# Scaling the rotation tables on GpSimd four tiles at a time in the course of the attention

### What does this kernel compute?

```python
q = l2norm(q) * qs                       # qs, ksc: one scale per column, [64]
k = l2norm(k) * ksc
# rotary_xpos
q = q * cos * scale + rotate_half(q) * sin * scale
k = k * cos / scale + rotate_half(k) * sin / scale
...
sim = einsum('bhwid,bhwjd->bhwij', bq * 8, look_around(bk))
sim = where(mask, -max, sim)
out = einsum('bhwij,bhwjd->bhwid', softmax(sim), look_around(bv))
```

### What does the change do?

`scale_tables(t)` is split into `scale_cos(c)` and `scale_sin(c)`, which scale the tables of four tiles with one instruction (cosines, 128x512) and two instructions (sines, 128x256 each); the count of scaling instructions per layer goes from 48 to 12. Tiles 0 to 3 are scaled between the last staging copies. The tables of the later chunks of four are scaled behind the probabilities of tiles 0, 4 and 8 (cosines) and 1, 5 and 9 (sines). No scaling stands between the first two cosine products. The waits of both users are counted by chunk.

```diff
@@ -27,7 +27,7 @@
 CHUNKS = [(c, min(P, HID - c)) for c in range(0, HID, P)]
 GROUP = 512
 GROUPS = N // GROUP
-AHEAD = 5
+CHUNK = 4
 NEG = -3.0e38
 EPS = 1e-5
 
@@ -390,13 +390,19 @@
 
 
 
-                def scale_tables(t):
-                    row = bass.ds(t, 1)
-                    cos, sin = (scaled[:, c, :, row, :].rearrange("p s o d -> p s (o d)") for c in range(2))
-                    g.tensor_tensor(cos, cos, qkscale[:, l], ALU.mult).then_inc(s_scaled, 1)
+                def scale_cos(c):
+                    rows = slice(CHUNK * c, CHUNK * (c + 1))
+                    v = scaled[:, 0, :, rows, :]
+                    g.tensor_tensor(v, v, qkscale[:, l][:, :, None, :].to_broadcast([P, 2, CHUNK, DH]),
+                                    ALU.mult).then_inc(s_scaled, 1)
+
+                def scale_sin(c):
+                    rows = slice(CHUNK * c, CHUNK * (c + 1))
                     for h in range(2):
                         o, i = slice(32 * h, 32 * h + 32), slice(32 * (1 - h), 32 * (1 - h) + 32)
-                        g.tensor_tensor(sin[:, :, o], sin[:, :, o], qkscale[:, l, :, i], ALU.mult).then_inc(s_scaled, 1)
+                        v = scaled[:, 1, :, rows, o]
+                        g.tensor_tensor(v, v, qkscale[:, l, :, i][:, :, None, :].to_broadcast([P, 2, CHUNK, 32]),
+                                        ALU.mult).then_inc(s_scaled, 1)
                 stage_h(0, 0)
                 stage_h(1, 1)
                 stage_h(2, 0)
@@ -405,13 +411,15 @@
                 pool.wait_ge(s_tab, 64 * (l + 1))
                 for t in range(4):
                     stage_h(TILES - 4 + t, t % 2)
-                    if t < 3:
-                        scale_tables(t)
+                    if t == 0:
+                        scale_cos(0)
+                    if t == 1:
+                        scale_sin(0)
 
 
 
                 def front(t, T):
-                    pool.wait_ge(s_scaled, 3 * T + 3)
+                    pool.wait_ge(s_scaled, 3 * (TILES // CHUNK * l + t // CHUNK + 1))
                     pool.wait_ge(s_qn, T + 1)
                     after(pool, s_tt, 2 * T)
                     g.tensor_tensor(tc.rearrange("p (s h) d -> p s h d", s=2), qn.rearrange("p (s h) d -> p s h d", s=2),
@@ -420,7 +428,6 @@
 
                 for t in range(2):
                     front(t, TILES * l + t)
-                    scale_tables(t + 3)
 
                 def step(t, u):
                     T = TILES * l + t
@@ -431,8 +438,12 @@
                         after(pool, s_pt, 2 * T)
                         g.tensor_tensor(pr.rearrange("p (b k) -> p b k", b=8), sc[u].rearrange("p (b k) -> p b k", b=8),
                                         sinv[:, :, None].to_broadcast([P, 8, P]), ALU.mult).then_inc(s_pn, 1)
-                        if not (isinstance(t, int) and t + AHEAD >= TILES):
-                            scale_tables(t + AHEAD)
+                        c = t // CHUNK + 1
+                        if c < TILES // CHUNK:
+                            if t % CHUNK == 0:
+                                scale_cos(c)
+                            if t % CHUNK == 1:
+                                scale_sin(c)
                 each_tile(0, TILES, step)
 
                 if l + 1 < DEPTH:
@@ -1105,7 +1116,7 @@
                                     ALU.mult).then_inc(s_qn, 1)
 
                 def times_sin(t, T, u):
-                    dve.wait_ge(s_scaled, 3 * T + 3)
+                    dve.wait_ge(s_scaled, 3 * (TILES // CHUNK * l + t // CHUNK + 1))
                     dve.wait_ge(s_qn, T + 1)
                     after(dve, s_tt, 2 * (T - 1))
                     qh, th = (z.rearrange("p (s h) d -> p s h d", s=2) for z in (qn, ts[u]))
```

### What does the profiler show before the change?

How to read it: one execution, slowest core, us unless ns; L and a number is a source line. 1 busy time by engine, 2 the same in 40 slices (tenths; PEclk the granted TensorE clock), 3 DMA queues, 4 the chain that set the end, 5 groups by cost and what they waited for, 6 DMA issues and landing times. The chain is left out here.

```text
span 586.2 us, 11856 instructions
## 1 busy us (share of the span) xinstructions
PE 502.5 (86%) x4405; PEld 413.0 (70%) x4405; DVE 416.7 (71%) x694; ACT 338.7 (58%) x969; POOL 283.3 (48%) x270
## 2 busy tenths in 40 slices
PE   6598999997896899999995969966999999986842
PEld 3367788885685789999873747855899998855531
DVE  1445644547899888888834697997988889517697
ACT  2315333333894676667667547965766676676431
POOL 7721000000135699998652110246899997333340
PEclk9859999997997899999998998998999999997986
DMA  8400000005535022222273001330122222200002
GB/s 293 116 1 2 0 1 1 1 1 100 159 136 154 2 75 74 75 77 84 73 150 52 1 1 73 126 139 16 37 77 83 85 86 74 67 7 1 0 0 72
DMA packets 42181, 37.67 MB, mean 64 GB/s; under 512 B 21987, under 2 KB 28429, under 8 KB 42125
## 3 DMA queue, kind: packets, MB, share of 16 engines
q1 hardware_dynamic: 42124, 36.92, 21.8%
HBM read 27.47 MB, written 9.44 MB: 63 GB/s over the span
## 5 line engine op out<-in xcount | busy, mean ns | idle before, releaser
L842 ACT ACTIVATE big<-ps,smax 128x128 f32<-128x128 f32 x256 | 90.1, 377 | 71.5 <-DVE smax L1121 71.2
L417 POOL TENSOR_TENSOR big<-big,scaled 128x1024 f32<-128x1024 f32 x32 | 87.4, 2732 | 31.1 <-PE ps L614 17.9
L613 PE MATMUL ps<-ident,big 128*128 128x128 f32 x256 | 62.5, 289 | 11.4 <-DVE big L1114 9.4
L432 POOL TENSOR_TENSOR big<-big,sinv 128x1024 f32<-128x1024 f32 x32 | 60.6, 1895 | 21.7 <-DVE sinv L1127 15.4
L635 PEld LDWEIGHTS ps<-kring,qt 64*64 64x64 f32 x1024 | 58.7, 139 | 15.8 <-issue 12.7
L635 PE MATMUL ps<-kring,qt 64*64 64x128 f32 x1024 | 66.6, 282 | 1.6 <-ACT qt L833 1.4
L1121 DVE TENSOR_REDUCE smax<-ps 128x4 f32<-128x512 f32 x64 | 43.5, 688 | 27.4 <-PE ps L635 27.3
L842 ACT ACTIVATION_READ_ACCUMULATOR big<-ps,smax 128x1 f32 x256 | 55.2, 216 | 0.0
L1103 DVE TENSOR_TENSOR big<-qk_all,rn 128x1024 f32<-128x1024 f32 x32 | 51.9, 1622 | 0.8
L389 POOL CAST hs_hi<-x 128x128 fp32r<-128x128 f32 x16 | 4.7, 299 | 91.8 <-DVE x L994 61.8
L613 PEld LDWEIGHTS ps<-ident,big 128*128 128x128 f32 x256 | 37.4, 146 | 15.1 <-issue 10.9
(11 more groups left out here) (161 smaller groups left out, 1370.4 us busy)
## 6 DMA issues: line engine op xcount, KB each, us to landing
v_dram<-v_tmp SPq DMA_DIRECT2D x32, 256.0 KB, 2.0
vs<-v_dram SPq DMA_DIRECT2D x32, 256.0 KB, 2.9
vm<-v_dram SPq DMA_DIRECT2D x62, 128.0 KB, 3.1
scaled<-in_xpos SPq DMA_DIRECT2D x8, 512.0 KB, 7.1
qk_all<-in_rope SPq DMA_DIRECT2D x4, 512.0 KB, 7.8
wqkv<-in_w_qkv SPq DMA_DIRECT2D x2, 768.0 KB, 7.2
scaled<-in_x SPq DMA_DIRECT2D x4, 256.0 KB, 4.8
out<-qk_all SPq DMA_DIRECT2D x4, 256.0 KB, 2.3
```

Source lines behind the costliest of these rows:

```text
L417: g.tensor_tensor(tc.rearrange("p (s h) d -> p s h d", s=2), qn.rearrange("p (s h) d -> p s h d", s=2), scaled[:, 0, :, bass.ds(t, 1), :]. ...
L432: g.tensor_tensor(pr.rearrange("p (b k) -> p b k", b=8), sc[u].rearrange("p (b k) -> p b k", b=8), sinv[:, :, None].to_broadcast([P, 8, P] ...
L613: mm(ps[:, bank, P * g:P * (g + 1)], cos[:, c:c + P], ident[:], is_transpose=True, start=True, stop=False)
L842: act_fn(sc[u][:, P * c:P * (c + 1)], ps[:, 2 + c // 4, P * (c % 4):P * (c % 4 + 1)], ACT.Exp, bias=smax[:, c:c + 1], accum_out=ssum[:, c: ...
```

### How long did it take before?

| | |
|---|---|
| time, median of 3 (lowest, highest) | 586.54 us (585.15, 588.01) |
| the profiled execution's own time | 587.97 us |
| its span | 586.2 us |
| mean granted clock of TensorE | 0.937 |
| busy: PE, DVE, ACT, POOL | 502.5, 416.7, 338.7, 283.3 us |
| POOL, cosine products L417, x32 | 87.4 us, mean 2732 ns |
| POOL, probabilities L432, x32 | 60.6 us, mean 1895 ns |
| POOL, scaling cosines L396, x32 | 36.0 us, mean 1127 ns |
| POOL, scaling sines L399, x64 | 31.2 us, mean 508 ns |

### What happened to the run time?

The kernel now needs 1.2% more time.

The changed kernel takes 591.34 us (median of 4 runs, 589.76 to 595.48) against 585.85 us for the kernel before (median of 4, 581.15 to 588.01). The ratio of the two is 1.0119 with a 95% interval of 1.008 to 1.0158, so it is 0.8% to 1.6% slower, 7.0 us by the ratio and 5.5 us by the medians. The profiled execution took 592.21 us, with a span of 590.3 us and a mean granted clock of 0.937, as before.

A forecast was written before the change was run, and what follows sets the result against it. TensorE was taken to set the pace in attention. Colliding products (1.6 us) and cosine scalings (3.4 us), less 0.5 to 1 us gained ahead of the loop, gave +4 us: 590.5 us, range 585.5 to 595.5.

The forecast's parts named there:

- A term of 1.6 us: Attention loop: about 20 tiles at 0.08 us each, with the cosine product starting beside VectorE's sine products, 7.15 us per tile.
- TensorE sets the pace before: Attention stage of both layers: TensorE has no gaps where GpSimd is full, so no saved GpSimd time lies on the path.
- The 21 us forecast for that work: GpSimd's wide scalings: 1.28 us per cosine instruction, 0.7 us per half of the sines, about 21 us instead of 67.2 us.
- Some 0.5 to 1 us comes back ahead of the loop: Ahead of the first attention tiles, where two scalings go: a gain of 0.5 to 1 us.
- The cosine scaling holds VectorE up by 0.7 us in the later tiles: Four tiles: the 1.28 us scaling after the probabilities delays normalisation or sine products; 3.4 us with two tiles at 0.3 us.
- In the first tile of each layer 0.3 us: Two tiles: the long cosine scaling behind the probabilities delays VectorE by 0.3 us each, part of the 3.4 us.
- The sine scaling should cost nothing: Sine tiles of the attention loop: the scaling should push the cosine product behind the sine products again, at no cost.
- The other side: Not slower, if VectorE's lost time hides under TensorE's 7.07 us per tile: 586.0 us; within 0.5% had chance 0.38.
- The step that carried the forecast: Attention loop: VectorE and GpSimd seem to take turns; the sine pair takes 3.45 us with the cosine product beside it.

### Why the kernel became slower, and where the prediction was right and wrong

In this part a tile's time runs from its probabilities on GpSimd to the next ones; a cosine or sine tile is one whose probabilities are followed by the scaling of four tiles' cosines or sines, and a plain tile has no scaling.

The main cause: in the attention loop VectorE has 1.96 us of idle time in an undisturbed tile of 7.07 us (busy for 5.11 us), and the bunched scalings take more than that from it in the tiles where they stand. In a cosine tile the scaling (1.27 us) starts just ahead of VectorE's normalisation, which takes 2.34 us instead of 1.23 us, and the late cosine product then gets between the two sine products, 3.12 us instead of 1.28 us: 2.95 us lost, and the tile takes 8.04 us. In a sine tile the sine products wait 0.72 us on the count of the scaling that they need, and then take 3.45 us: 2.89 us lost, 7.95 us. The loss less the idle time would be 0.99 and 0.93 us; measured are 0.98 and 0.89 us over a plain tile of 7.06 us. Behind VectorE the score maxima, the exponentials and with them TensorE come late. With all scaling moved out of the loop and the same wide instructions the kernel took 583.38 us, ratio 0.9956 (0.9923 to 0.9989), and no tile of the middle took more than 7.20 us. With only the wide cosines left in the loop, their tiles took 8.04 and 8.05 us again and the kernel 589.58 us. With the narrow instructions of before, but four tiles' worth bunched in the same places, it took 598.77 us; spread over all tiles, as before the change, they left every tile of the middle at 7.06 to 7.09 us. So it is the bunch in the loop that costs, and not the width. VectorE's idle time isn't the only limit: in the cosine tile with the narrow bunch (7.71 us) VectorE lost 0.63 us only, and GpSimd was busy for all 7.71 us.

The prediction said 590.5 us, and 591.34 us were measured. That is closer than its steps deserve. It added +4 us to 586.5 us; measured are +5.5 us by the medians, +7.0 us by the ratio and +7.8 us in the stretches that the change touches. A term of 1.6 us was not there, one of about 5.2 us (six sine tiles) was missing, and one was about 0.5 us too small; the first offsets a part of the others, and 585.85 us instead of 586.5 us for the kernel before brings the time itself nearer still. Point by point:

- TensorE sets the pace before, so GpSimd's saved time gives nothing in the loop. Right. GpSimd's work on the tables fell from 67.2 to 27.5 us, its total by 39 us, and the plain tiles went from 7.08 to 7.06 us. The 21 us forecast for that work are its undisturbed cost: 21.9 us with all scaling out of the loop, where a sine instruction takes 741 ns (0.7 us were estimated) instead of 1100 ns.
- Some 0.5 to 1 us comes back ahead of the loop. Right in kind; 1.2 us came back in the two layers.
- Most tiles, about 20, run in a mode where the cosine product falls on the sine products, at 0.08 us each, 1.6 us. Wrong: that step read two tiles at the end of the loop before (7.15 us, sine products 3.45 us) as a lasting state. After the change the first of two plain tiles still has the collision (sine products 3.37 us) and the second has not (1.28 us), and the two take 14.1 us together, 7.06 to 7.07 us each. With no scaling in the loop the tiles of the middle take 7.06 to 7.08 us with sine products of 1.28 us: TensorE releases the cosine product in both kinds of tile, but here about 0.64 us behind the start of the sine products instead of 0.15 us, and it is GpSimd's product that takes longer (2.87 us). With the scalings two tiles earlier the collision did last for both plain tiles, and they took 7.13 to 7.14 us, close to the 0.08 us each that the prediction gave. Why the release comes earlier in one run than in another stays open.
- The cosine scaling holds VectorE up by 0.7 us in the later tiles. The mechanism is right and is what the run with cosines alone shows; the term was too small, 0.98 us measured. Only one of its two effects was counted: the sum took either the normalisation or the sine products as delayed, and both are (1.11 and 1.84 us).
- In the first tile of each layer 0.3 us. It took 7.94 us in the first layer against 7.81 us before, 0.13 us more, but 6.71 us with no scaling in the loop: what stood there before was costly already. In the second layer it took 9.03, 9.09 and 8.49 us, in this order.
- The sine scaling should cost nothing. Wrong, and the largest miss: 0.86 to 0.89 us in each of six tiles. The scaling was to push the cosine product behind the sine products; instead it held the sine products too, and both started together (0.04 us apart). The step looked at the order of the engines' instructions and left out the wait: the sines of four new tiles are scaled in the very tile in which VectorE first needs them (behind the probabilities of tile 5 the sine products are those of tile 8). With the sines scaled first and no wait on them, the later of the two tiles (now with the cosines) took 7.61 us instead of 7.95 us; with the scalings two tiles earlier, the sine tile fell to 7.49 us. With the scaling in the narrow instructions of before but bunched, the wait grew by 0.85 us and the tile by 0.84 us. So the wait is a part of the 0.89 us, but how large a part isn't shown: the tile got 0.34 and 0.46 us cheaper without it, in the one case with another scaling in the tile, in the other with GpSimd busy for all 7.49 us of it and VectorE's products only 0.53 us longer.
- The other side, that VectorE's lost time stays hidden under TensorE's 7.07 us, holds for tiles with one collision: sine products of 3.37 us lose 2.09 us, about the 1.96 us of idle time, and the tile still takes 7.06 us. It fails where a scaling takes more.

The step that carried the forecast, that the two engines take turns rather than share, holds in the rows of every run: with the cosine product held behind the sine products, for one, the normalisation started 0.62 us behind the probabilities (1.90 us) and took 2.35 us, 1.12 us more than undisturbed. The Trainium skill states it on the page "SBUF — State Buffer", section "Who interferes with whom": a VectorE instruction with two SBUF inputs contends with a GpSimd instruction that reads SBUF. Its section "SBUF: two separate sides" adds that whichever starts first has the shared ports for its whole instruction. By that rule, the trace agrees: the normalisation (two SBUF inputs) took 2.34 us, 1.11 us more than undisturbed, when the 1.27 us scaling was 0.01 us ahead of it, and 1.22 us, with the scaling at 2.26 us, when it was 0.10 us ahead itself; the copy out of PSUM (one input, none in SBUF) took 0.68 us in every tile shown, beside the cosine product or a scaling on GpSimd.

What stays open: the split of a cosine tile's 0.98 us between the longer normalisation and the longer sine products, and the split of a sine tile's 0.89 us between the wait and the collision. No run separates them.

### What carries over to other kernels?

Work of an engine that isn't the bottleneck can be cut by 39 us and the kernel still become slower, when what is left is bunched: ask how much idle time the neighbour has per tile (here 2.0 us of VectorE) and what the bunch takes from it in one tile, by waits on ports and waits on counts together. Look also at how long before its first use such work is ready, and whether it can be done where both engines have time: two tiles earlier in the same loop gave a ratio of 1.0051 instead of 1.0119, and the same wide instructions between the staging copies of the projection gave 0.9956. A collision seen in two or three tiles is not yet a steady state; ask which release puts the instructions there, and whether it will do so again in the next tile.

### What was not expected of the hardware?

Forcing the two products into an order did not help: with the cosine product held behind the sine products the kernel took 596.02 us (ratio 1.0172), because the turn that VectorE no longer lost there it lost at its normalisation, 2.35 to 2.90 us instead of 1.23 us in the plain tiles, behind probabilities of 1.90 us. A lead of 0.01 us of the scaling over the normalisation or of 0.10 us the other way moved about 1 us from one engine to the other. And a busy GpSimd was in part a waiting one: the same scaling of the cosines of one tile took 0.45 us where it met nothing and 1.43 us where it met the normalisation, in the kernel before.
